# Pairwise bilinear interactions: a third of the pairs computed with the batch on the partitions

## The diff under test

The fields 0 to 7 (tiles k = 0 to 3, NEAR) and the fields 8 to 39 form 256 of the 780 pairs, which are now "far" steps, 64 per chunk; 131 "near" steps remain. In a far step the stationary operand is a block of q of 64 features x 128 batch items and the moving operand holds the matrices of eight pairs, so T has 128 batch items on the partitions and 2 x 8 pairs x 64 features along the free dimension. VectorE multiplies it with the gathered rows of fields 0 to 7, which are kept untransposed (near_rows). The sum over 64 features is then along the free dimension: VectorE takes it with one tensor_reduce in 31 far steps of the first chunk and 22 of each other chunk, ScalarE in the other 159 with 16 accumulating copies of 64 elements each, in place. The 256 sums of a chunk (zb) are transposed by eight matmuls at the chunk's end (turn_far) and copied to z as two more blocks. The far steps are spread over the chunk; in the first chunk they follow the arrival of the tiles. The own pairs use four 64x64 matmuls straight from q, and ScalarE's four copies for them have half as many elements. Buffers are resized: fewer gather slots (6 for 10), 8 instead of 12 tiles of q held twice, and h2 and the output row share the buffers of z and h1. The diff, cut to its core:

```diff
--- before.py
+++ after.py
...
+NEAR = 4
+NF = 2 * NEAR
 STEPS = []
 for _k in range(KP):
-    STEPS += [(_k, m) for m in range(_k)]
+    STEPS += [(_k, m) for m in range(0 if _k < NEAR else NEAR, _k)]
     if _k % 4 == 3:
         STEPS.append((_k, None))
-NS = len(STEPS)
-FIRST = [STEPS.index((k, 0)) if k else 0 for k in range(KP)]
-OWN = [STEPS.index((4 * d + 3, None)) for d in range(KP // 4)]
-
-GROUP, LAG = 4, 2
+FAR = [(k, t) for k in range(NEAR, KP) for t in range(ROWT)]
+NR, NB = len(STEPS), len(FAR)
+NS = NR + NB
+
+
+def _orders():
+
+    first = []
+    for k in range(KP):
+        near = [r for r in range(NR) if STEPS[r][0] == k]
+        far = [b for b in range(NB) if FAR[b][0] == k]
+        items = [((j + 0.5) / len(near), ("near", r)) for j, r in enumerate(near)]
+        items += [((j + 0.4) / len(far), ("far", b)) for j, b in enumerate(far)]
+        first += [item for _, item in sorted(items)]
+    spread, near = [], 0
+    far_at = {6 + b * 180 // NB: b for b in range(NB)}
+    for n in range(NS):
+        if n in far_at:
+            spread.append(("far", far_at[n]))
+        else:
+            spread.append(("near", near))
+            near += 1
+    return [first] + [spread] * (CHUNKS - 1)
+
+
+ORDER = _orders()
...
+def by_vector(c, b):
+
+    k, t = FAR[b]
+    return (k <= 8 if c == 0 else b < 7) or t == 3
...
+GROUP, LAG, FAR_LAG = 4, 2, 2
 ZT = 64
-NZ = -(-2 * NS // ZT)
-LAST_Z = 2 * NS // ZT * ZT
+NZ = -(-2 * NR // ZT)
+LAST_Z = 2 * NR // ZT * ZT
+NZF = NB // ROWT * 2 * NF // P
+NZALL = NZ + NZF
 
 GRAN = 1024
-W_COL = [0]
-for _k, _m in STEPS:
-    W_COL.append(W_COL[-1] + (P if _m is not None else 2 * P))
-NW = W_COL[-1] // GRAN
-
-G_SLOTS, W_SLOTS, T_SLOTS, R_SLOTS = 10, 4, 3, 8
-TWICE = 12
+PER_GRAN = GRAN // P
+NW = -(-NR // PER_GRAN)
+
+G_SLOTS, W_SLOTS, F_SLOTS, T_SLOTS, R_SLOTS, B_SLOTS = 6, 4, 3, 3, 8, 3
+TWICE = 8
...
-def pair_of(n, h, half):
-    k, m = STEPS[n]
+def pair_of(r, h, half):
+    k, m = STEPS[r]
     if m is None:
-        a = k - 3 + 2 * h + (1 - half)
+        a = k - 3 + 2 * h + half
         return 2 * a, 2 * a + 1
     return 2 * m + h, 2 * k + half
...
+        def pairs_of_far(products, added, b):
+
+            k, t = FAR[b]
+            first = (k - NEAR) * 2 * NF
+            return products.rearrange("p h (j e) -> p (h j) e", e=E), added[:, t, first:first + 2 * NF]
...
             def own_pairs(c, d):
                 act.wait_ge(q_ready, c * KP + 4 * d + 4)
                 if c + d > 0:
-                    act.wait_ge(product_ready, (c * NS + OWN[d - 1] if d else (c - 1) * NS + OWN[-1]) + 1)
-                at = q_place(c, 4 * d)
-                even, odd = q[:, at:at + 4:2, :], q[:, at + 1:at + 4:2, :]
-                nc.scalar.copy(own_p[0:64, :, :], even[0:64])
-                nc.scalar.copy(own_p[64:128, :, :], odd[64:128])
-                nc.scalar.copy(own_q[0:64, :, :], odd[0:64])
-                nc.scalar.copy(own_q[64:128, :, :], even[64:128]).then_inc(own_ready, 1)
+                    last_c, last_d = (c, d - 1) if d else (c - 1, KP // 4 - 1)
+                    act.wait_ge(product_ready, last_c * NS + NEAR_AT[last_c][STEPS.index((4 * last_d + 3, None))] + 1)
+                at = [q_place(c, 4 * d + a) for a in range(4)]
+                nc.scalar.copy(own_q[0:64, 0, :], q[64:128, at[0], :])
+                nc.scalar.copy(own_q[64:128, 0, :], q[64:128, at[1], :])
+                nc.scalar.copy(own_q[0:64, 1, :], q[0:64, at[2], :])
+                nc.scalar.copy(own_q[64:128, 1, :], q[0:64, at[3], :]).then_inc(own_ready, 1)
+
+            def add_far(c, b):
+                act.wait_ge(product_ready, c * NS + FAR_AT[c][b] + 1)
+                if c > 0:
+                    act.wait_ge(far_turned, c)
+                products, sums = pairs_of_far(far_product[:, (c * NB + b) % B_SLOTS, :, :], zb, b)
+                for j in range(2 * NF):
+                    last = nc.scalar.activation(products[:, j, :], products[:, j, :], ACT.Copy,
+                                                accum_out=sums[:, j:j + 1])
+                last.then_inc(scalar_added, 1)
 
             def keep_z(c, blk):
-                act.wait_ge(summed, c * NS + min((blk + 1) * ZT // 2, NS))
+                act.wait_ge(summed, c * NR + min((blk + 1) * ZT // 2, NR))
                 if blk < NZ - 1:
                     nc.scalar.copy(z[:, blk, :], z_ps[:, :]).then_inc(z_ready, 1)
                 else:
                     nc.scalar.copy(z_last[0:96, c, :], z_ps[0:96, :]).then_inc(z_ready, 1)
 
+            def keep_far(c):
+                act.wait_ge(far_turned, c + 1)
+                nc.scalar.copy(z[:, NZ - 1:NZALL - 1, :], t_ps[:, TURN_SLOT[c] % T_SLOTS, :, :]).then_inc(far_ready, 1)
+
...
+                    last_c, last_n = divmod(c * NS + n - FAR_LAG, NS)
+                    if last_c >= 0 and ORDER[last_c][last_n][0] == "far":
+                        b = ORDER[last_c][last_n][1]
+                        if not by_vector(last_c, b):
+                            add_far(last_c, b)
...
+            def near_product(c, n, r):
+                count = c * NR + r
+                k, m = STEPS[r]
+                if count >= R_SLOTS:
+                    dve.wait_ge(summed, count - R_SLOTS + 1)
+                if m is None:
+                    dve.wait_ge(own_ready, c * (KP // 4) + k // 4 + 1)
+                dve.wait_ge(t_ready, c * NS + n + 1)
+                at = q_place(c, k)
+                by = own_q[:, :, :] if m is None else q[:, at:at + 1, :].to_broadcast([P, 2, B])
+                nc.vector.tensor_tensor(product[:, count % R_SLOTS, :, :],
+                                        t_ps[:, SLOT_OF[c, n] % T_SLOTS, :, :], by, ALU.mult)\
+                  .then_inc(product_ready, 1)
+
+            def far_products(c, n, b):
+                count = c * NB + b
+                k, t = FAR[b]
+                if count >= B_SLOTS:
+                    was = divmod(count - B_SLOTS, NB)
+                    if by_vector(*was):
+                        dve.wait_ge(vector_added, VECTOR_ADDED[was])
+                    else:
+                        dve.wait_ge(scalar_added, SCALAR_ADDED[was])
+                dve.wait_ge(t_ready, c * NS + n + 1)
+                by = near_rows[:, c % 2, t:t + 1, :].to_broadcast([P, 2, B])
+                nc.vector.tensor_tensor(far_product[:, count % B_SLOTS, :, :],
+                                        t_ps[:, SLOT_OF[c, n] % T_SLOTS, :, :], by, ALU.mult)\
+                  .then_inc(product_ready, 1)
+
+            def add_far(c, b):
+                dve.wait_ge(product_ready, c * NS + FAR_AT[c][b] + 1)
+                if c > 0:
+                    dve.wait_ge(far_turned, c)
+                products, sums = pairs_of_far(far_product[:, (c * NB + b) % B_SLOTS, :, :], zb, b)
+                nc.vector.tensor_reduce(sums, products, AX.X, ALU.add).then_inc(vector_added, 1)
+
             for c in range(CHUNKS):
-                for n in range(NS):
-                    i = c * NS + n
-                    k, m = STEPS[n]
-                    if i >= R_SLOTS:
-                        dve.wait_ge(summed, i - R_SLOTS + 1)
-                    dve.wait_ge(t_ready, i + 1)
-                    at = q_place(c, k)
-                    by = own_q[:, :, :] if m is None else q[:, at:at + 1, :].to_broadcast([P, 2, B])
-                    nc.vector.tensor_tensor(product[:, i % R_SLOTS, :, :],
-                                            t_ps[:, SLOT_OF[c, n] % T_SLOTS, :, :], by, ALU.mult)\
-                      .then_inc(product_ready, 1)
+                for n, (kind, i) in enumerate(ORDER[c]):
+                    if kind == "near":
+                        near_product(c, n, i)
+                    else:
+                        far_products(c, n, i)
+                    if n > 0 and ORDER[c][n - 1][0] == "far" and by_vector(c, ORDER[c][n - 1][1]):
+                        add_far(c, ORDER[c][n - 1][1])
 
...
+            def multiply_near(c, n, r):
+                k, m = STEPS[r]
+                use = c * NW + r // PER_GRAN
+                if r % PER_GRAN == 0:
                     pe.wait_ge(w_in[use % W_SLOTS], 16 * (use // W_SLOTS + 1))
+                if r == 0 or STEPS[r - 1][0] != k:
+                    pe.wait_ge(q_ready, c * KP + k + 1)
                 wait_slot(SLOT_OF[c, n])
                 out = t_ps[:, SLOT_OF[c, n] % T_SLOTS, :, :]
-                ws = w[:, use % W_SLOTS, col:col + (2 * P if m is None else P)]
+                col = r % PER_GRAN * P
+                ws = w[:, use % W_SLOTS, col:col + P]
                 if m is None:
-                    pe.wait_ge(own_ready, c * (KP // 4) + k // 4 + 1)
-                    nc.tensor.matmul(out[:, 0, :], ws[:, 0:P], own_p[:, 0, :], start=True, stop=True)
-                    last = nc.tensor.matmul(out[:, 1, :], ws[:, P:2 * P], own_p[:, 1, :], start=True, stop=True)
+                    at = [q_place(c, k - 3 + a) for a in range(4)]
```

(176 more changed lines are left out.)

121 lines of the change are left out of this document (72 added, 49 removed).

## The computation

```python
B, N, E = (2048, 40, 64)                       # batch, fields, embedding
e = stack([tbl_f[ids[:, f]] for f in range(40)], axis=1)
p, q = e[:, rowidx], e[:, colidx]              # 780 pairs i < j
z = einsum('bie,fie,bif->bi', p, param, q)     # param: (64, 780, 64)
h = concatenate([z, dense_ctx], axis=1)        # 780 + 16 features
h = maximum(h @ W_top1 + b_top1, 0)            # 796 x 512
h = maximum(h @ W_top2 + b_top2, 0)            # 512 x 256
y = h @ W_top3                                 # 256 x 1
```

## Where the time went without the edit

| | before |
|---|---|
| time, median | 1333.73 us |
| profiled execution, own time | 1333.64 us |
| its span in the trace | 1331.8 us |
| TensorE (PE) busy | 1284.0 us, 96% |
| VectorE (DVE) busy | 902.3 us, 68% |
| ScalarE (ACT) busy | 166.2 us, 12% |
| GpSimd (POOL) busy | 604.7 us, 45% |
| granted TensorE clock, mean | 0.997 of full speed |

### Profiler output for the unedited kernel

The page is one execution under the profiler, slowest core; times in us unless marked ns, Lnnn a source line. Parts: engine busy times, 40 slices in busy tenths (PEclk is TensorE's granted clock), DMA queues, the critical chain, the costliest instruction groups (busy, mean ns, idle before and its releaser), DMA issues.

```text
span 1331.8 us, 16649 instructions
## 1 busy us (share of the span) xinstructions
PE 1284.0 (96%) x6864; PEld 456.6 (34%) x6864; DVE 902.3 (68%) x783; ACT 166.2 (12%) x217; POOL 604.7 (45%) x646
## 2 busy tenths in 40 slices
PE   0699999999999999999999999999999999999999
PEld 0233333333333333333343333333334333333333
DVE  0377777777527788778715878877761777888870
ACT  0111102001111101000121110100121110100101
POOL 7777777777777771666622660466500000000000
PEclk9899999999999999999999999999999999999999
DMA  5122222222212221222201221222210111111100
GB/s 170 42 60 74 75 74 74 74 60 75 59 43 74 75 74 55 70 71 72 66 14 42 79 63 49 61 70 71 70 32 16 49 48 48 48 48 48 33 0 1
DMA packets 37795, 77.34 MB, mean 58 GB/s; under 512 B 14404, under 2 KB 14404, under 8 KB 37576
## 3 DMA queue, kind: packets, MB, share of 16 engines
q1 hardware_dynamic: 17232, 55.26, 13.0%
q0 software_dynamic: 20480, 21.01, 6.9%
q10 hardware_dynamic: 8, 0.01, 0.0%
HBM read 76.22 MB, written 0.01 MB: 57 GB/s over the span
## 4 chain that ended last, share of the span: by engine, by line
PE 93%; POOL 4%; issue 1%; DMA 0%; ACT 0%
PE t_ps L351 50%; PE z_ps L365 27%; PE t_ps L378 6%; POOL rows L211 4%; PE x_ps L331 3%; PE t_ps L390 2%; PE t_ps L345 1%; PE t_ps L346 1%; PE t_ps L381 1%; PE t_ps L352 1%; PE t_ps L398 1%; DMA rows<-tbl,ids_sb 0%; DMA ids_sb<-ids 0%; ACT z_last L249 0%; ACT y_sb L265 0%
## 5 line engine op out<-in xcount | busy, mean ns | idle before, releaser
L314 DVE TENSOR_TENSOR product<-t_ps,q 128x1024 f32<-128x1024 f32 x760 | 878.9, 1216 | 297.8 <-PE t_ps L352 297.8
L211 POOL DMA_INDIRECT rows<-tbl,ids_sb x640 | 604.1, 944 | 355.9 <-issue 185.6
L352 PE MATMUL t_ps<-q,w 64*128 64x512 f32 x1520 | 713.6, 608 | 0.0
L351 PE MATMUL t_ps<-q,w 64*128 64x512 f32 x1520 | 713.0, 607 | 0.0
L351 PEld LDWEIGHTS t_ps<-q,w 64*128 64x128 f32 x1520 | 262.7, 187 | 395.1 <-DVE product L314 199.9
L365 PE MATMUL z_ps<-product,ones 128*32 128x512 f32 x3120 | 378.3, 599 | 0.0
L352 PEld LDWEIGHTS t_ps<-q,w 64*128 64x128 f32 x1520 | 262.7, 187 | 0.0
L365 PEld LDWEIGHTS z_ps<-product,ones 128*32 128x32 f32 x3120 | 82.0, 109 | 267.7 <-DVE product L314 143.4
L231 ACT COPY q<-x_ps 128x512 f32<-128x512 f32 x80 | 46.8, 585 | 662.1 <-PE x_ps L331 662.1
L331 PE MATMUL x_ps<-ident,rows 128*128 128x128 f32 x320 | 54.6, 295 | 44.8 <-DMA rows<-tbl,ids_sb 44.8
L314 DVE TENSOR_TENSOR product<-t_ps,own_q 128x1024 f32<-128x1024 f32 x20 | 24.5, 1224 | 93.7 <-PE t_ps L346 93.3
(11 more groups left out here) (21 smaller groups left out, 89.6 us busy)
## 6 DMA issues: line engine op xcount, KB each, us to landing
w<-w_steps SPq DMA_DIRECT2D x100, 512.0 KB, 3.4
rows<-tbl,ids_sb POOLq DMA_INDIRECT x640, 2.4
w_sb<-w SPq DMA_DIRECT2D x1, 1792.0 KB, 10.7
w_sb<-w SPq DMA_DIRECT2D x1, 512.0 KB, 11.3
ids_sb<-ids SPq DMA_DIRECT2D x1, 240.0 KB, 8.9
z_last<-dense_t SPq DMA_DIRECT2D x1, 128.0 KB, 8.7
ids_sb<-ids SPq DMA_DIRECT2D x1, 80.0 KB, 2.1
y<-y_sb ACTq DMA_DIRECT2D x4, 2.0 KB
```

What stands on the lines that cost most here:

```text
L211: nc.gpsimd.indirect_dma_start(rows[:, s, t, h * E:(h + 1) * E], None, tables[2 * k + h], bass.IndirectOffsetOnAxis(idx, axis=0)).then_inc ...
L314: nc.vector.tensor_tensor(product[:, i % R_SLOTS, :, :], t_ps[:, SLOT_OF[c, n] % T_SLOTS, :, :], by, ALU.mult)\
L351: nc.tensor.matmul(out[:, 0, :], ws[0:64, 0:P], x[0:64], start=True, stop=True)
L352: last = nc.tensor.matmul(out[:, 1, :], ws[64:128, 0:P], x[64:128], start=True, stop=True)
```

## Measured

The kernel now needs 3.7% less time.

The changed kernel takes 1284.39 us (median of 4, 1283.48 to 1284.77) against 1333.72 us: 49.3 us less, ratio 0.9629 with a 95% interval of 0.9612 to 0.9646. That is half of the forecast gain of 98.7 us; the time lies inside the range.

A forecast was written before the change was run, and what follows sets the result against it. The prediction took TensorE to bound the steady stretches, with VectorE close behind. TensorE alone came to 1333.7 - 118 - 17 + 5 = 1204 us, VectorE to 1213 at most; with 30 us allowed for collisions it predicted 1235 us, range 1195 to 1310.

The forecast's parts named there:

- That TensorE bounds the old kernel in its steady stretches: Old kernel's steady stretches: TensorE is 93% of the chain that ended last; only the start belongs to the gathers.
- That TensorE alone would end at 1204 us after the change: Whole changed kernel: TensorE's work taken from 1333.7 us by the savings, plus the added transposes, gives 1204 us.
- 118 + 17 - 5: TensorE: 118 us of sums saved, 17 us from the own pairs' matmul passes, about 5 us added by transposes.
- That VectorE's work would be 1014 us: VectorE: 97 reductions at a product's 1.16 us add 112 us to 902, thus 1014 us.
- The 30 us allowed for the two engines colliding: TensorE and VectorE, full at different moments, lose time to each other: 30 us allowed.
- VectorE's (1213 at most): VectorE's 1014 us plus standing idle at the start (53 us) and in layers and transposes (146 us): 1213 at most.
- ScalarE at 0.3 us per accumulating copy, off the path: ScalarE: 2544 small accumulating copies at an estimated 0.3 us, 763 us, fitting beside its other work.
- The way to the slower side, ScalarE as the wall: At 0.45 us per copy ScalarE needs 335 us a chunk, holds the product slots; about 1350 us; slower 0.17.

## Looking back

### Why the prediction was right on the direction and twice too high on the gain

**Main cause.** The change took 120 us off TensorE, and 72 us of it came back as TensorE waiting for VectorE. With VectorE's products (its multiplications of TensorE's results) cut to half their columns the changed kernel took 1212.6 us instead of 1284.4, and the kernel before 1332.4 instead of 1333.8: VectorE costs the changed kernel 72 us and cost the old one next to nothing. 35 of the 72 us go when VectorE's 97 reductions over 1024 elements shrink to 16 elements each (1249.3 us; this and the 1212.6 us are single runs). The other 37 us are then the part that the products cost by themselves; since two engines wait for each other, such a split holds only in that order of removal.

**How TensorE's saving turned into a wait.** A step's multiplication takes TensorE 0.86 us (two passes of 0.43) and its product takes VectorE 1.13 us. In the old kernel TensorE was the slower one only thanks to the sums, which took it 1.85 us after every four steps; VectorE used that time to catch up, and then waited 0.87 to 1.94 us before the next four products. In the new one a third of the steps (the far ones, with the batch on the partitions) has no sum on TensorE, so that VectorE has less time to catch up, and it has reductions besides: in the timeline twelve products and a reduction follow each other between two waits of 0.8 and 0.9 us. TensorE waits for its three PSUM slots instead: its idle time before a multiplication that ended with an instruction of VectorE comes to 27 us, and to nothing in the old kernel; the rest of its loss lies in its busy time, 1200 us against 1156 with half products. In the later part of the second chunk a far step comes every 3.76 us. With half products it comes every 3.54 us, which is what TensorE needs; VectorE needs 2.81 products (the far step's and those of 1.81 near steps) and a quarter of a reduction per far step, 2.81 x 1.13 + 0.25 x 1.13 = 3.46 us. Two engines with nearly equal loads and three slots between them lose 0.22 us per far step, while neither is saturated; more slots were not tried. By chunks, from the first product of one to the first of the next (of chunk 3, to the end of its last product):

| us | chunk 0 | chunk 1 | chunk 2 | chunk 3 |
|---|---|---|---|---|
| before | 308.6 | 318.5 | 318.5 | 311.5 |
| changed | 302.9 | 301.3 | 302.2 | 299.9 |
| changed, half products | 281.8 | 286.2 | 286.5 | 280.1 |
| changed, tiny reductions | 287.9 | 295.4 | 295.1 | 292.4 |

With half products chunk 0 gives back most, 21 us, and 15 of it come with the reductions alone: VectorE takes every sum of the tiles that arrive first, 31 of its 97 reductions in this chunk. Its first 30 steps took 65.1 us before, 72.0 after, and 63.7 with tiny reductions. Here VectorE is nearly full and TensorE is not. From 100 to 140 us (busy us of TensorE, its weight loads, VectorE, ScalarE, GpSimd), before and after:

```profile
100.00:140.00 40.00, 40.00 (x236) 13.95 (x228) 31.19 (x28) 6.52 (x8) 30.25 (x33) 1.00 0.28 80
100.00:140.00 40.00, 34.77 (x181) 11.20 (x181) 38.14 (x34) 16.73 (x109) 30.25 (x33) 1.00 0.29 74
```

**Point by point.**

- That TensorE bounds the old kernel in its steady stretches: right. Halving VectorE's products changed the old kernel by 0.1%, and taking two passes from each of 20 steps for the own pairs made it 14.0 us faster.
- That TensorE alone would end at 1204 us after the change: nearly right, 1212.6 us was measured with VectorE out of the way. A quarter of the forecast 118 + 17 - 5 = 130 us is 32.5 us a chunk. With half products the table has 32 us off chunks 1 and 2, 31 off chunk 3 and 27 off chunk 0, where the gathers hold the start (7% of that run's chain, 4% before). The own pairs (fields of one tile) alone, changed in the old kernel, brought 14.0 us where 17 were forecast. TensorE itself gained 0.9 us in each of their 20 steps, so the forecast of its work held; of the five steps in the first chunk only 1.5 us arrived.
- That VectorE's work would be 1014 us: right (1004.8), a reduction takes what a product takes.
- The 30 us allowed for the two engines colliding: here the sum failed. The loss was named and its size missed by 42 us: it measured 72 us. The forecast had itself found TensorE's load (1204 us) and VectorE's (1213 at most) equal to 1%, and then took a small allowance for that, with no row behind it. The profile before had a row that bore on it: four products in 4.62 us, followed by a wait of about 1 us. That wait was the whole slack per four steps. With fewer sums on TensorE and a reduction of 1.13 us in at least every fourth far step, the loads are 3.54 and 3.46 us per far step, so that 0.08 us of slack is left, and in the first chunk, where the reductions are densest, VectorE is nearly full; loads added up over the whole span do not show that.
- ScalarE at 0.3 us per accumulating copy, off the path: right on the path, and a little high on the cost. The pair of instructions takes 0.24 us, ScalarE is 58% busy in all, and with the bursts replaced by one small copy each the kernel took 1284.25 us, the same. The Trainium skill (ScalarE: Activation LUTs, What ACT_TABLE_LOAD costs) gives 186 ns and 0.833 ns per element for an activation with immediate scale and bias, an estimate of 239 ns for 64 elements; the trace agrees with 242 ns for the first instruction of the pair.
- The way to the slower side, ScalarE as the wall, did not happen, but its mechanism exists: with all sums of the last three chunks on ScalarE the kernel took 1307.1 us, with ScalarE 99.9% busy in the middle of a chunk and 54% of the chain. Far steps then come every 4.04 us, against 3.8 us for the 16 accumulating copies of one and ScalarE's other copies. So moving all those reductions to ScalarE does not bring the 35 us; whether moving some of them would was not tried.

Whether the 14 us of the own pairs still count in the changed kernel, where VectorE holds TensorE, was not tried either.

### What to carry to other kernels

When a change lightens the engine that sets the time, ask what the next one's load is in the same stretch, and read from the old profile how long it waits per round: that wait, less what the change adds to the second engine's work, is all that the change can win there before the second engine is the wall. Two engines whose loads come out equal within a few per cent, with few buffers between them, can take longer than either (here 3.76 us per far step against 3.54 and 3.46); cutting the work of one of them in both kernels shows how much. Work that is moved to a third engine has to fit into the stretch in which it arises, not into the whole span.

### What the runs showed that was not expected

- An accumulating copy of ScalarE over 64 elements is two instructions in the trace, 242 and 188 ns, but the next pair starts 0.24 us after the last: summing both (1087 us) would overstate it, the busy time is 741.8 us for all of ScalarE.
- Four 64x64 matmuls with 512 columns on the four quarters of TensorE start within 0.02 us of each other; their two passes are 0.48 us apart. The step takes 1.02 us, where two 128x128 matmuls took 1.92 us for the same pairs.
- A product over 512 columns in all took VectorE 690 ns and one over 1024 took 1216 ns, in both kernels, so half a product costs 57% of a whole one.
